# Short filler matmuls between TensorE's steps behind the experts of a transformer block

## What was changed

A new step `fill.b.n` stands at eleven places of TensorE's order. It issues 4n matmuls of the 128 x 128 float16 tile of ones with itself, 128 columns each, into a part of a PSUM bank that nothing reads: bank 6 in the first (`fill.6.2`), bank 4 in all others, where it first waits until the sixth pair of exponentials has been read out. In all these are 64 matmuls, 8 ahead of `last_column`, 12 ahead of `first.0`, and 44 behind.

```diff
     text = {
         "pe": (
-            "own_spread masks.0 last_query own_q last_scores scores.0 masks.1 last_turn scores.1 last_values masks.2 last_column "
-            "turn.0 last_project scores.2 aggregate turn.1 turn.2 turn.3 first.0 values.0 turn.4 turn.5 second.0 turn.6 values.1 "
-            "first.1 values.2 turn.7 values.3 values.4 values.5 second.1 values.6 values.7 first.2 own_turn own_x3 second.2 first.3 "
-            "own_norm_turn gates second.3 broadcast "),
+            "own_spread masks.0 last_query own_q last_scores scores.0 masks.1 last_turn scores.1 last_values masks.2 fill.6.2 last_column "
+            "turn.0 last_project scores.2 aggregate turn.1 turn.2 turn.3 fill.4.3 first.0 values.0 turn.4 turn.5 fill.4.2 second.0 turn.6 "
+            "values.1 fill.4.1 first.1 values.2 turn.7 values.3 values.4 values.5 fill.4.1 second.1 fill.4.1 values.6 values.7 first.2 own_turn "
+            "fill.4.1 own_x3 fill.4.1 second.2 fill.4.2 first.3 own_norm_turn gates fill.4.1 second.3 fill.4.1 broadcast "),
...
+            def fill(b, n):
+
+                if b == 4:
+                    pe.wait_ge(p_exp, 12)
+                for _ in range(4 * n):
+                    pe.matmul(bank[b][:, 128:256] if b == 6 else bank[b][:, 384:512], ones16[:, :], ones16[:, :], start=True, stop=True)
+
...
-                   "broadcast": broadcast,
+                   "broadcast": broadcast, "fill": fill,
```

## The computation

```python
x = x + _L0_xattn_ref(ctx, _layernorm(x), ...)      # top-k masked sigmoid scores
x = x + _L0_ffn_ref(_layernorm(x), ...)             # 16 experts, top 4 by router
x = x + _L1_xattn_ref(_layernorm(x), ctx, ...)      # 16 heads, causal, then Wout
x = x + _L1_ffn_ref(_layernorm(x), ...)
return x

# _L1_xattn_ref
scores = einsum('bhqd,bhkd->bhqk', qh, kh) * inv_sqrt_d     # causal mask
out = einsum('bhqk,bhkd->bhqd', softmax(scores), vh) @ Wout.T

# _L1_ffn_ref
thought = layer_norm(x)[:, -1, :] @ agg_w + agg_b           # one column: the last token
for _ in range(4):
    t = gelu(layer_norm(thought) @ d1_w + d1_b)
    thought = thought + (t @ d2_w + d2_b)
broadcast = (thought @ bc_w + bc_b)[:, None, :]
out = x + sigmoid(x @ gate_w + gate_b) * broadcast
return layer_norm(out)
```

## The kernel as it stood

| what | us |
|---|---|
| time, median of 3 | 120.58 (120.56 to 121.34) |
| span of the profiled execution, slowest core (2) | 118.8 |
| spans of cores 2 to 5 | 118.3 to 118.8 |
| spans of cores 0, 1, 6, 7 | 115.7 to 116.0 |
| TensorE busy on core 2 | 104.6 (88%) |
| VectorE busy on core 2 | 86.9 (73%) |
| ScalarE busy on core 2 | 63.3 (53%) |

### One profiled run, no edit

One profiled execution on the slowest core, in us unless ns is written; L12 is line 12 of the kernel. 1 busy time (PEld: TensorE's weight loads), 2 busy tenths in 40 slices (PEclk: granted clock), 3 DMA queues, 4 the chain that ended last, 5 costly groups with the idle time before them and its releaser, 6 DMA issues.

```text
span 118.8 us, 2996 instructions; the slowest of 8 cores (115.7 to 118.8 us)
## 1 busy us (share of the span) xinstructions
PE 104.6 (88%) x1140; PEld 84.5 (71%) x1140; DVE 86.9 (73%) x317; ACT 63.3 (53%) x150; POOL 31.5 (27%) x50
## 2 busy tenths in 40 slices
PE   6799999976997999999999999999796999769910
PEld 1477753675987999998999998863374899556700
DVE  0189999254975945899999971778999988867361
ACT  4211838990998566886577781114889822111100
POOL 4120687796000224990000000200001101114210
PEclk9999999999999999999999999999999555555555
DMA  3889999999999999872857000000000000000001
GB/s 101 105 243 323 325 285 332 329 352 354 333 328 328 350 332 314 305 178 66 220 169 177 19 0 0 6 0 0 0 0 6 3 6 0 6 0 6 0 0 44
DMA packets 5135, 17.65 MB, mean 149 GB/s; under 512 B 705, under 2 KB 1089, under 8 KB 5122
## 3 DMA queue, kind: packets, MB, share of 16 engines
q1 hardware_dynamic: 5122, 17.47, 47.7%
HBM read 17.34 MB, written 0.13 MB: 147 GB/s over the span
## 4 chain that ended last, share of the span: by engine, by line
PE 56%; DVE 18%; POOL 9%; issue 9%; ACT 4%; POOLq 1%; DVEq 0%
PE bank L491 14%; PE bank L509 8%; POOL slots L965 5%; PE bank L345 4%; DVE mx L1330 4%; PE bank L488 4%; PE bank L623 3%; DVE chain L1165 2%; PE bank L734 2%; PE bank L741 2%; PE bank L395 2%; PE bank L400 2%; PE bank L636 2%; DVE slots L1172 1%; PE bank L682 1%
## 5 line engine op out<-in xcount | busy, mean ns | idle before, releaser
L491 PE MATMUL bank<-xn,slots 128*128 128x129 f32 x192 | 23.7, 276 | 0.5 <-DVE xn L1096 0.3
L491 PEld LDWEIGHTS bank<-xn,slots 128*128 128x128 f32 x192 | 22.4, 191 | 0.8 <-issue 0.8
L345 PE MATMUL bank<-ones 128*128 128x512 f16 x30 | 11.3, 525 | 1.2 <-POOL mhalf L948 1.2
L509 PE MATMUL bank<-h,slots 128*128 128x129 f32 x88 | 11.4, 276 | 0.0
L509 PEld LDWEIGHTS bank<-h,slots 128*128 128x128 f32 x88 | 10.5, 191 | 0.0
L835 ACT ACTIVATE g<-bank,gb 128x129 f32<-128x129 f32 x24 | 7.4, 360 | 5.4 <-PE bank L491 5.4
L1165 DVE SCALAR_TENSOR_TENSOR chain<-stage,chain 128x512 f16<-128x512 f32 x13 | 9.4, 749 | 0.6 <-ACT chain L872 0.6
L965 POOL TENSOR_TENSOR slots<-slots 128x1536 f16<-128x1536 f32 x3 | 9.3, 3103 | 1.6 <-ACT slots L788 1.6
L1022 POOL TENSOR_TENSOR crstd<-cvar,mhalf 128x1 f32<-128x1 f32 x5 | 2.7, 547 | 25.7 <-DVE cvar L1267 25.7
L1145 DVE TENSOR_SCALAR u<-bank,ub 128x129 f32<-128x129 f32 x24 | 7.2, 343 | 3.0 <-PE bank L491 3.0
L872 ACT ACTIVATE chain<-stage 128x512 f16<-128x512 f32 x13 | 7.8, 619 | 2.7 <-DMA stage<-in_chain 2.7
(11 more groups left out here) (292 smaller groups left out, 229.2 us busy)
## 6 DMA issues: line engine op xcount, KB each, us to landing
slots<-in_experts SPq DMA_DIRECT2D x16, 768.0 KB, 18.7
stage<-in_chain SPq DMA_DIRECT2D x13, 256.0 KB, 3.7
pack<-in_pack SPq DMA_DIRECT2D x1, 605.0 KB, 8.4
late<-in_late SPq DMA_DIRECT2D x1, 256.0 KB
ctx<-in_ctx SPq DMA_DIRECT2D x1, 192.5 KB, 2.4
xT<-in_xT SPq DMA_DIRECT2D x1, 129.0 KB, 2.4
wkv<-in_wkv SPq DMA_DIRECT2D x1, 128.0 KB, 3.5
out_x<-slots SPq DMA_DIRECT2D x1, 128.0 KB, 1.7
```

The costliest lines, as they stand in the source:

```text
L345: pe.matmul(b[:, :], ones16[:, :], ones16[:, :].unsqueeze(1).broadcast_to([P, 4, P]), start=True, stop=True)
L491: mm = pe.matmul(o, w32(e, which, kt, m), x[:, kt, :], start=(kt == 0), stop=(kt == KT - 1))
L509: mm = pe.matmul(o, w32(e, 2, kt, m), h[e % RING][:, kt, :], start=False, stop=(last and m == kt == KT - 1))
```

## Expected

The prediction took TensorE at half clock to delay the chain behind the experts. Full clock saves 4.3 us of TensorE time, 3 us net of vector, scalar and filler costs: 120.6 - 3 = 117.6 us, range 116.8 to 121.6.

## On the chip

Change in run time: +1.0%.

With the fillers the kernel takes 122.0 us (median of 4, 121.4 to 122.6), against 120.6 before: 1.010 times the time of before, 95% interval 1.0056 to 1.0144. It is slower by about 1%, where 2.5% less was predicted.

The account below looks back on a forecast made before the run.

Parts of the forecast that it names:

- full clock would be worth 3 us net: Part behind the experts: 4.3 us of TensorE time saved, less vector and scalar steps and filler cost, leaves 3 us.
- fillers would cost a few tenths: All filler steps: they cost a few tenths of a us where they outlast a wait.
- The clock would hold: Ahead of the fall at 92 to 93 us: twelve fillers take 0.73 us, close the 0.70 us gap; clock holds.
- 0.3 + 0.7 + 0.7 + 0.7: Savings in us at full clock: own_turn, the two 256-column products and the broadcast shrink by about these amounts.
- The transposes on the path would shrink by 1.9 us: Float transposes on the path behind the experts: at full clock they shrink by about 1.9 us.
- 4.3 us: TensorE time saved at full clock by transposes, own_turn, two 256-column products and broadcast, before vector, scalar and filler costs.
- The way to the other side: Clock falls anyway; some 24 of 44 later fillers meet no wait, adding 2.9 us: about 123.5 us; slower given 0.20.
- The case of a fall put off to 100 us: Clock falls only at 100 us or so, instead of 92 to 93: kernel time 119.5 to 120.5 us.

## Review

### Why the prediction was wrong

The prediction was 117.6 us, within 116.8 to 121.6; the measured time is 122.0. Two terms of its sum failed: that full clock would be worth 3 us net, and that fillers would cost a few tenths. The main cause of the slower kernel: the last two filler steps, eight matmuls around `second.3`, stand on the path at half clock and cost 0.82 us by themselves, while the other 56, with the clock that they hold, gain nothing to 0.7 us, by the core, where 3 us were expected, and nothing on the cores that ended last. Put alone into the kernel before, the eight lengthened the part behind the experts (from the `last_values` product to the end of the broadcast) from 30.06 to 30.88 us on all eight cores. Taken out of the changed kernel, they shortened it by 0.80 to 0.84 us on cores with the same course of the clock, and the time of the whole kernel then could not be told from that of before (ratio 1.0008, 0.9978 to 1.0038).

Step by step:

- **The clock would hold, with 12 fillers closing the wait of 0.70 us ahead of the fall.** Right in kind, wrong in length. The clock fell 9.0 to 9.5 us into the part before. With the change it first fell at 14.5 to 18.2 us on six cores and at 5.2 and 5.6 us on two, and to the end it held on none. With only the first two filler steps it held to 11.6 us on three cores, to 13 to 16 us on three others, and fell at 4.9 and 5.3 us on two. The last 12 us of the part, with both 256-column products of the own tokens and the broadcast, ran mostly at half clock, so the 2.4 us predicted for these (0.3 + 0.7 + 0.7 + 0.7) were nearly all missing. Where the clock was full again from 21.7 to 25.1 us, the part gained 0.3 us: 30.17 us, against 30.51 on a core whose clock stayed at half after its fall at 17.0 us.

- **The transposes on the path would shrink by 1.9 us.** They did shrink, from 0.95 to 0.47 us for four (94.53 to 95.00 us on core 5), but the chain gained 0.39 us by `second.1`. Of 1.9 us, 0.4 arrived, though the clock did hold there. At half clock TensorE was the last to finish; at full clock it is mostly VectorE. The chain of waits of a core with the change, 92 to 99 us:

```profile
92.05 0.61 DVE slots L1342
92.66 0.14 issue
92.80 0.63 PE bank L623 x4
93.42 0.45 PE bank L690 x8
93.87 0.38 PE bank L741 x16
...
97.31 0.70 DVE slots L1342
98.02 0.05 issue
98.06 0.46 PE bank L636 x12
98.52 0.24 PE bank L690 x4
98.76 0.38 PE bank L741 x16
```

  Before, the chain from 91.15 to 100.58 us was TensorE alone, with 1.89 us for eight of its transposes. Now VectorE's steps, with its copies of turned probabilities (L1342, 0.68 us each), end the waits, and the fillers (L690) stand in the chain behind them, with 0.45 and 0.24 us. With the first six filler steps alone, cores that held the clock past 16 us gained 0.3 to 0.43 us over the kernel before; with the first two alone, up to 0.64. The dependent vector steps, for which the prediction took off, together with the fillers' own cost, only 1.3 of 4.3 us, keep most of the rest.

- **Fillers would cost a few tenths.** They cost more than the clock gave. All five steps of the tail alone added 0.87 us to the part where the clock stayed at half. The three ahead of `own_x3`, `second.2` and `first.3` cost only 0.06 us of this, since waits of 0.47 and 1.18 us take them up. The two around `second.3` make up the other 0.81 us: TensorE comes to `second.3` straight from the gate product, and ahead of the broadcast, behind two bias products, the trace of the kernel before shows no wait either. Four fillers take 0.43 us at half clock. The prediction priced a filler rightly (0.12 us estimated, 0.11 measured) but charged the fillers without a wait only to the case in which the clock falls as before.

- **The way to the other side: a clock that falls all the same, 24 fillers without a wait, 123.5 us.** Its price was nearly right where the fall stayed: put alone into the kernel before, the 20 fillers of the middle made the part 1.83 us longer on the cores whose clock fell as before, and the last 24 made it 0.87 us longer, together 2.70 us for all 44, where 2.9 was predicted; the kernel with the 20 took 122.4 us in one execution. But it isn't what happened. The change was slower with a clock that held 5 to 9 us longer on most cores. The case of a fall put off to 100 us came true on several cores, and its price of 119.5 to 120.5 us was too low: the fillers behind it weren't charged, of which the last eight alone cost 0.8 us.

- **Left out: the moment of the fall is not the same on every core.** On two of eight cores the clock fell at 5.2 and 5.6 us already. The same early fall occurred with the last two steps alone, where nothing ahead of it had been changed, and cost 0.04 us up to `first.0` and nothing at the end of the part. In the changed kernel the 12 fillers ahead of `first.0` took 1.26 us at half clock in a place where the slower transposes had already used up most of the wait, and the chain came 0.8 us late. With only the four steps behind `first.0`, two cores whose clock fell early and came back had a part of 29.63 and 29.64 us; with the first two steps added it was 30.31 us at nearly the same course of the clock. So on such cores the fillers that were to hold the clock cost about 0.7 us. In the changed kernel the part came to 30.88 us on one of these cores, as long as on the core whose clock held to 14.5 us. The time is that of the slowest of eight cores, so one such core is enough; this fits with the version without the last two steps being no faster than before, though its part took 29.33 to 29.81 us on three cores: it took 30.05 to 30.15 on the four that fell early, and 30.06 on one that fell at 14.4.

What stays open: the longest part grew by 0.82 us and the time by 1.2 us (by the ratio) to 1.4 (by the medians). The cores enter the part between 80.2 and 84.0 us from core to core and execution to execution, also where no instruction ahead of it differs. The time of the kernel before also varied: it was 120.38 to 121.92 us, median 121.1, in eleven executions of a later series, and against that median 122.0 would be 0.9 us more. Whether the rest of the difference lies in either wasn't settled.

### What to carry to other kernels

In this kernel fillers were free only inside waits that still existed when they ran. So price each step twice, at half clock and at full, and against the wait that is left at that place in each case. Ahead of a product of the longest chain that starts without a wait, a filler adds to the path, and near the end of a kernel little work is left that a faster clock could speed up: eight short matmuls cost 0.82 us there, and the other 56 gave 0.73 at best. The clock's course can differ from core to core, so look at all cores: here the slowest of eight set the time, and it gained nothing. And when a faster clock is to shorten a chain, ask first which engine finishes last once TensorE is quick; here it was VectorE, and of 1.9 us only 0.4 arrived.

### What the runs showed of the hardware that was not expected

- The clock did not come back although TensorE had hardly a gap. In the kernel before it was 4.00 of 4.00 us busy at a granted clock of 0.50 (96 to 100 us), in a stretch mostly of products of one, two and 17 columns, and on no core did the clock return in the 20 us up to the end of the broadcast. On core 6 with the change it did return, at 91.4 us, after 12 float transposes at half clock and with the last of 12 fillers. It also happened without fillers: with only the four middle steps, the clock came back at 91.1 and 91.7 us on two cores whose first filler ran some 2 us later. But with the first two filler steps in the kernel, it came back 8.3 to 9.0 us into the part on all ten cores (of four kernels) that had the early fall; without them, on two of nine (of three kernels).

- The early fall: with the same instructions up to that point, the clock fell 4.9 to 5.6 us into the part on some cores and not on others: on none of eight in the trace of before, on three of eight with the last two filler steps alone. The Trainium skill, page "TensorE: Matmul & The Clock Gate", section "What's actually happening", says that the activity window which sets the clock is free-running and doesn't start anew with a kernel, so that the moment of a change depends on where the work falls in it. These runs are in keeping with that, though they don't show the window itself: the early fall came on two to four of the eight cores in each experiment.

- Products of one column start 26 ns apart at either clock: sixteen take 0.42 us before the fall (91.15 to 91.57) and 0.42 us after it (96.40 to 96.82). The Trainium skill, same page, section "Wait — 56ns, not 53.3ns?", states a floor of about 25 ns from start to start however small the matmul is; the trace agrees. So these products gained nothing from the clock in this kernel.
